# One read over two PSUM banks in place of two reads, in a three-stage attention block (one core)

## The chip, the cores and the metric

The kernel runs on one core of a Trainium2 chip. The metric is the device time of one execution in microseconds (us): lower is better. Engines are named as in the profile: PE is TensorE's matmul side and PEld its weight loads, DVE is VectorE, ACT is ScalarE, POOL is GpSimd, SP issues most DMAs. PSUM is the memory that TensorE writes to. All buffers named p... here lie in it, one bank being 512 float32 numbers of each of 128 partitions.

## The reference, cut to what matters

```python
h = _L0_tok_ref(x, L0_tok_W, L0_tok_b)            # 36 patches of 768 values per image -> 256
h = concatenate([h, txt], axis=1)                 # 36 + 128 = 164 tokens, 32 samples
h = h + _L0_attn_ref(_layernorm(h), W_Q, W_K, W_V)        # causal, one head of 256
h = h + _L0_ffn_ref(_layernorm(h), g_info, W_qkv, W_proj, b_proj)

# _L0_ffn_ref: all 32 x 164 tokens are ONE sequence of the batch dimension used above;
# 16 heads of 16, per sample:
logits = einsum('bqhd,bkhd->bhqk', q * scale, k)
a_pos = softmax(where(key_mask_pos, logits, -inf)); a_neg = softmax(where(key_mask_neg, logits, -inf))
x_pos, x_neg = a_pos @ v, a_neg @ v
# 5 register tokens take the mean of both, each other token the one of its own class
out = concatenate([reg_out, tok_out]) @ W_proj + b_proj
```

The second attention is what the change touches: for each of 32 samples, 16 heads, 164 keys and 169 query columns (164 and the 5 registers a second time, for the second class).

## The kernel before, in words

`first_phase` does the patches, the first attention and the projections q and k of the second one, and takes about the first half of the time. `second_phase` does the second attention. It is a hand-written pipeline over samples: `run_steps` emits 36 steps, of which steps 8 to 31 are a loop of four steps per turn. Step t works on the scores "a" of sample t (lag 0), on the scores "b" and exponentials of sample t-2 (lag 2), on the sums of samples t-2 and t-3, and on the output of samples t-3 and t-4. Each engine runs its own list in the order written, and semaphores tie the lists together.

A sample has 16 heads in 8 sets of two (`NSETS`). For each set TensorE makes two score matrices, six matmuls each: "a" (queries as rows, 3 blocks of 164 columns) for the row maxima, and "b" (keys as rows, 3 blocks of 169 columns) for the exponentials. Set i goes to bank i % 2 of `pA` (for a: of i ^ 1) and of `pB`. VectorE reads the maxima out of `pA` into `mx` (`a_max`, L1348), ScalarE the exponentials out of `pB` into `em` (`e_set`, L1289).

TensorE's list has four bursts per step, `BURSTS`, of two sets each: (0,1), (2,3), (4,5), (6,7). Here they are called b01, b23, b45 and b67, and max23 or exp23 is what reads the sets of b23. Between the bursts stands other work. After b01: `pv_group` twice (em times values, into `pO`, L1175), `max_rows` (a transpose of the negated maxima into `pX`, L1186), and, ahead of these, in steps of odd number `project(2)` (L1232). After b23: `c1_first` and `c1_tail` (transposes of `os_`, L1195 and L1202). After b45: `pv_group` and `c2` (L1211). After b67: `pv_group`, with `project(0)` ahead of it in steps of even number and `project(1)` behind it in steps of odd number (L1232).

Each set waits for the banks that it overwrites, and this is the place around the change:

```python
need(pe, s["a_max"], NG * n + i - 1)      # waits_a: maxima of set i-2 have been read
need(pe, s["e_ready"], NG * n + i - 1)    # waits_b: exponentials of set i-2 have been read
```

So the first set of a burst waits for the first read of the burst before, and the second set for the second.

Other links: `denominators` (L1357) and `norm` (L1366) on VectorE stand after the maxima of set 3 and need c1; `c2` needs norm; `of_copy` (ScalarE, L1283) needs c2; `registers` (POOL, L980) needs of_copy; `project(0)` needs registers. `mt_copy` (L1270) and `os_copy(1)` (L1277) on ScalarE stand after the exponentials of set 1 and feed c1. Step 0 and 1 have no "b" (TensorE does value projections, L144, beside "a"), steps 32 and 33 no "a". ScalarE's function table for the exponential is loaded once, ahead of the first exponential, in step 2.

Of the kernel before, what the change touches and what calls it, by code (L numbers as in the profile page):

```python
# [7 lines left out]
ALU = mybir.AluOpType  # L8
ACT = mybir.ActivationFunctionType
AX_X = mybir.AxisListType.X  # L10

B, D = 32, 256
NTOK, NTXT = 36, 128
T = NTOK + NTXT
PATCH = 768
H, DH, REG = 16, 16, 5
P = 128
# [4 lines left out]
TQ = T + REG  # L23
# [26 lines left out]
def need(eng, sem, count):  # L50

    if not isinstance(count, int) or count > 0:
        eng.wait_ge(sem, count)
# [7 lines left out]
def run_steps(eng, stages, first, loop_from, loop_to, last, unroll):  # L61

    def one(step, t, u):
        for lag, total, emit in stages:
            if t is not None and (lag + total <= loop_from or lag >= loop_to):
                continue
            if t is None:  # L70
                n = step - lag
                if 0 <= n < total:
                    emit(n, n % unroll, n // unroll)
            else:
                emit(t * unroll + (u - lag), (u - lag) % unroll, t + (u - lag) // unroll)

    for step in range(first, loop_from):
        one(step, None, 0)
    with eng.Fori(loop_from // unroll, loop_to // unroll) as t:
        for u in range(unroll):  # L80
            one(None, t, u)
    for step in range(loop_to, last):
        one(step, None, 0)
# [48 lines left out]
def values_out(nc, vall, p, first, tails, done):  # L132

    if first is not None:
        nc.scalar.activation(vall[:, p, 0:2, :].rearrange("p b d -> p (b d)"), first, ACT.Copy, scale=1 / UP).then_inc(done, 1)
    if tails is not None:
        nc.scalar.activation(vall[0:PT, p, 2, :], tails[0:PT, 0:D], ACT.Copy, scale=1 / UP).then_inc(done, 1)
# [689 lines left out]
def second_phase(nc, block, first, keep, scratch, consts16, out):  # L827
# [3 lines left out]
    with ExitStack() as ctx:  # L831
        def sb(name, shape, dt=F32):
            return ctx.enter_context(nc.sbuf_tensor(name, shape, dt))

        def sem(name):
            return ctx.enter_context(nc.semaphore(name))

        def ps(name, shape):
            return ctx.enter_context(nc.psum_tensor(name, shape, F32))
# [5 lines left out]
        mx = [sb(f"mx{j}", [P, 3 * NSETS]) for j in range(2)]  # L845
        mh = [sb(f"mh{j}", [P, 3 * NSETS], F16) for j in range(2)]
        mr = [sb(f"mr{j}", [3 * NSETS, P], F16) for j in range(2)]
        em = sb("em", [P, NSETS, 3 * TQ])
# [11 lines left out]
        ext, rng, dd = (sb(m, [4 * H, 2]) for m in ("ext", "rng", "dd"))  # L860
        g2, gd = sb("g2", [2, 1]), sb("gd", [2, 2])

        pA = [ps(f"pA{j}", [P, 512]) for j in range(2)]
        pB = [ps(f"pB{j}", [P, 512]) for j in range(2)]
        pO = ps("pO", [P, 2, 512])
        pX = ps("pX", [P, 2, 512])
        pM16 = pX[:, 1, :].bitcast(F16)
# [10 lines left out]
        s = {n: sem(n) for n in names}  # L878
# [8 lines left out]
        NG = NSETS  # L887
# [5 lines left out]
        LOOP = (8, 32)  # L893
        NSTEP = 36
# [355 lines left out]
        @block.scalar  # L1250
        def _(act):
            def v_evac(i):

                act.wait_ge(v_out, i + 2)
                values_out(nc, vall, VORDER[i], *VBANKS[(i + 1) % 2], va_ready)

            def late_v(i):
                def emit(n, k, half):
                    if i < VLATE[n]:
                        v_evac(VEARLY + sum(VLATE[:n]) + i)  # L1260
                return emit

            for p in range(2, VEARLY):
                v_evac(p)

            def mt_copy(n, k, half):
                act.wait_ge(s["mt_done"], n + 1)
                if not isinstance(n, int) or n >= 2:
                    act.wait_ge(ld_shift[(k - 2) % 4], 64 * (half + 1 if k >= 2 else half))
                nc.scalar.activation(mr[k % 2][:, :], pM16[0:3 * NSETS, 0:P], ACT.Copy).then_inc(s["mt_evac"], 1)  # L1270

            def os_copy(i):

                def emit(n, k, half):
                    act.wait_ge(s["pv_done"], 4 * n + 2 * i + 2)
                    need(act, s["c1_done"], 2 * n)
                    nc.scalar.activation(os_[:, i::2, :], pO[:, i, 0:2 * TQ].rearrange("p (a t) -> p a t", a=2),  # L1277
                                         ACT.Copy).then_inc(s["os_ready"], 1)
                return emit

            def of_copy(n, k, half):
                act.wait_ge(s["c2_done"], n + 1)
                nc.scalar.activation(of[k % 2][:, 0:KC * TQ], pX[:, 0, 0:KC * TQ], ACT.Copy).then_inc(s["of_copied"], 1)  # L1283

            def e_set(i):
                def emit(n, k, half):
                    act.wait_ge(s["b_done"], NG * n + i + 1)
                    need(act, s["pv_done"], 4 * (n - 1) + 2 * (i // 4) + 1 + i % 2)
                    nc.scalar.activation(em[:, i, :], pB[i % 2][:, 0:3 * TQ], ACT.Exp).then_inc(s["e_ready"], 1)  # L1289
                return emit  # L1290

            between = {1: [(1, B, mt_copy), (3, B, os_copy(1))], 5: [(3, B, of_copy)], 7: [(2, B, os_copy(0))]}
            for i in range(max(VLATE)):
                between.setdefault((3 * i + 2) * NG // (3 * max(VLATE)), []).append((0, 2, late_v(i)))
            run_steps(act, [stage for i in range(NG) for stage in [(2, B, e_set(i))] + between.get(i, [])], 0, *LOOP, NSTEP, 4)

        @block.vector
        def _(dve):
# [41 lines left out]
                        dve.memset(pB[j][GAP * m + 32:GAP * m + 64, 2 * TQ:3 * TQ], 0.0).then_inc(s["b_clear"], 1)  # L1340

            def a_max(i):
                def emit(n, k, half):
                    first = i ^ 1
                    dve.wait_ge(s["a_done"], NG * n + i + 1)
                    if i == 0:
                        need(dve, s["mh_ready"], n - 1)
                    dve.tensor_reduce(mx[k % 2][:, 3 * first:3 * first + 3], pA[first % 2][:, 0:3 * T].rearrange("p (u t) -> p u t", t=T),  # L1348
                                      AX_X, ALU.max).then_inc(s["a_max"], 1)
                return emit  # L1350

            def denominators(i):
                def emit(n, k, half):
                    r = QTAIL if i else P
                    dve.wait_ge(s["c1_done"], 2 * n + 1 + i)
                    t4 = pX[0:r, i, :].rearrange("p (h e) -> p h e", e=32)
                    dve.reciprocal(rd[0:r, i, :].rearrange("p (h a) -> p h a", a=1), t4[:, :, 16:17]).then_inc(s["rd_ready"], 1)  # L1357
                return emit
# [13 lines left out]
            def residual(part):  # L1372
                def emit(n, k, half):
# [8 lines left out]
                    else:  # L1382
# [3 lines left out]

            between = {1: [(4, B, residual(0)), (4, B, residual(2))], 3: [(3, B, denominators(0)), (3, B, norm(0)), (3, B, denominators(1)), (3, B, norm(1))],
                       7: [(3, B, residual(1))]}
            run_steps(dve, [(2, 1, clear_b)] + [stage for i in range(NG) for stage in [(0, B, a_max(i))] + between.get(i, [])], 0, *LOOP, NSTEP, 4)

# [58 lines left out]
```

## Time and profile before

| | us |
|---|---|
| median of 3 runs (lowest, highest) | 639.85 (639.56, 641.26) |
| the profiled execution: its own time | 643.61 |
| its span | 641.8 |
| TensorE's, VectorE's and ScalarE's matmul or busy time in it | 575.8, 424.1, 330.1 |
| steps 4 to 31 of the second phase, 28 steps | 252.75 |

The page of the profile gives, for each engine, its busy time and its share of the span; then the chain of work that ended last, followed back from the last instruction, with shares by engine and line ("issue" is time in which nothing shown was waited for; a name with q at its end, as ACTq, is an engine's queue handling a wait or a register). A timeline gives instructions with start, duration and count; rows with a count over 1 are instructions merged in one row. Ends of matmuls are modelled.

### The profile page before, as it was taken

The numbers are of one execution on the slowest core, as the hardware profiler recorded it, in microseconds if no ns is written. First come the engines' busy times: TensorE is split into PE (matmuls) and PEld (weight loads), VectorE is DVE, ScalarE is ACT, GpSimd is POOL, SyncE is SP. The second block draws the span as 40 slices with busy tenths as digits, with TensorE's granted clock in tenths as the row PEclk, the third lists the DMA queues.
The fourth block names the chain that finished last, engine by engine and source line by source line (L and its number), as shares of the span: only waits on it lengthen the run. The fifth ranks groups of instructions, "written<-read, shape, count | busy, mean of one in ns | idle before, by whom it ended". The sixth has DMA issues, their size and how long they took to land.

```text
span 641.8 us, 24438 instructions
## 1 busy us (share of the span) xinstructions
PE 575.8 (90%) x8737; PEld 409.3 (64%) x8737; DVE 424.1 (66%) x1084; ACT 330.1 (51%) x795; POOL 141.0 (22%) x356
## 2 busy tenths in 40 slices
PE   4776999999999999979398999999999999999996
PEld 3654777777777777657265666666666666666663
DVE  0247778878888878752045777777777777777732
ACT  0016445655466664542125666565666666565662
POOL 4010112121121120113201233322322233322320
PEclk9979899999999999989787999999999999999999
DMA  6741188899999998887331223222222222222100
GB/s 226 217 132 30 51 111 110 126 129 120 117 113 139 139 100 105 106 109 89 55 46 47 60 90 91 83 72 82 88 67 74 69 88 88 78 68 86 55 18 29
DMA packets 83834, 59.39 MB, mean 93 GB/s; under 512 B 61152, under 2 KB 73056, under 8 KB 83784
## 3 DMA queue, kind: packets, MB, share of 16 engines
q1 hardware_dynamic: 83784, 58.72, 49.1%
q8 instruction: 32, 0.52, 0.4%
q14 instruction: 18, 0.15, 0.1%
HBM read 30.18 MB, written 23.65 MB: 84 GB/s over the span
## 4 chain that ended last, share of the span: by engine, by line
PE 67%; DVE 10%; issue 6%; ACT 5%; DMA 4%; POOL 3%; SPq 3%; DVEq 0%; ACTq 0%; POOLq 0%
PE pO L1175 13%; PE pP L411 10%; PE pX L1232 8%; PE pB L1131 6%; PE pV L411 3%; PE pS L411 3%; PE pP L381 3%; PE pT L418 3%; PE pX L1195 3%; PE pX L1211 3%; PE pA L1131 2%; DVE mx L1348 2%; ACT os L1277 2%; PE pX L1202 2%; PE pB L144 1%
## 5 line engine op out<-in xcount | busy, mean ns | idle before, releaser
L1348 DVE TENSOR_REDUCE mx<-pA 128x3 f32<-128x492 f32 x256 | 159.2, 663 | 91.9 <-PE pA L1131 91.0
L1289 ACT ACTIVATE em<-pB 128x507 f32<-128x507 f32 x256 | 137.9, 589 | 40.3 <-PE pB L1131 40.3
L1175 PE MATMUL pO<-em,vm 128*32 128x169 f32 x2048 | 95.1, 315 | 1.1 <-issue 0.3
L1131 PE MATMUL pA<-ks,qs 50*64 50x164 f16 (+1 forms) x1536 | 85.8, 241 | 11.0 <-DMA ks<-class_rows 11.0
L1131 PE MATMUL pB<-qs,ks 51*64 51x169 f16 (+1 forms) x1536 | 87.3, 242 | 5.0 <-issue 2.5
L1131 PEld LDWEIGHTS pB<-qs,ks 51*64 51x64 f16 (+1 forms) x1536 | 54.5, 104 | 38.5 <-issue 38.3
L1175 PEld LDWEIGHTS pO<-em,vm 128*32 128x32 f32 x2048 | 58.4, 110 | 27.0 <-issue 16.1
L411 PE MATMUL pP<-x2t,wqk 128*128 128x328 f16 x384 | 59.5, 305 | 4.6 <-DVE x2t L773 2.7
L1131 PEld LDWEIGHTS pA<-ks,qs 50*64 50x64 f16 (+1 forms) x1536 | 53.2, 106 | 13.0 <-issue 13.0
L1232 PE MATMUL pX<-wp,of 128*128 128x256 f32 (+2 forms) x256 | 53.4, 397 | 3.1 <-POOL of L980 2.3
L411 PEld LDWEIGHTS pP<-x2t,wqk 128*128 128x128 f16 x384 | 35.6, 98 | 25.5 <-issue 5.9
L349 POOL TENSOR_SCALAR ve<-mv 128x3 f32<-128x3 f32 x32 | 6.3, 196 | 193.0 <-DVE mv L720 192.8
L1277 ACT ACTIVATE os<-pO 128x338 f32<-128x338 f32 x64 | 28.4, 444 | 26.5 <-PE pO L1175 26.0
L411 PE MATMUL pV<-wvs,x1t 128*128 128x256 f16 (+2 forms) x384 | 40.7, 278 | 0.0
L1232 PEld LDWEIGHTS pX<-wp,of 128*128 128x128 f32 (+2 forms) x256 | 29.4, 156 | 16.8 <-POOL of L980 6.2
L381 PE MATMUL pP<-wt,xi 128*128 128x256 f32 x108 | 30.6, 448 | 8.5 <-DMA xi<-xt 5.0
L619 ACT ACTIVATE qsq<-pP 128x656 f32<-128x656 f32 x16 | 11.5, 717 | 50.3 <-PE pP L411 50.3
L411 PEld LDWEIGHTS pV<-wvs,x1t 128*128 128x128 f16 (+2 forms) x384 | 31.5, 102 | 7.5 <-issue 3.6
L980 POOL TENSOR_TENSOR of<-of 128x10 f32<-128x10 f32 x32 | 6.7, 209 | 133.3 <-ACT of L1283 133.3
L381 PEld LDWEIGHTS pP<-wt,xi 128*128 128x128 f32 x108 | 24.1, 229 | 13.5 <-DMA xi<-xt 5.0
L418 PE MATMUL pT<-con,x 128*128 128x128 f32 (+1 forms) x192 | 26.5, 274 | 6.6 <-DVE x L725 6.6
L1366 DVE SCALAR_TENSOR_TENSOR on<-pX,con,rd 128x256 f32<-128x256 f32 x64 | 30.7, 480 | 2.3
(171 smaller groups left out, 992.9 us busy)
## 6 DMA issues: line engine op xcount, KB each, us to landing
q_stack<-qhl SPq DMA_DIRECT2D x96, 84.5 KB, 4.0
k_stack<-khl SPq DMA_DIRECT2D x96, 82.0 KB
qs<-q_stack SPq DMA_DIRECT2D x58, 132.0 KB
ks<-k_stack SPq DMA_DIRECT2D x58, 128.1 KB
vall<-x2t SPq DMA_DIRECT2D x15, 328.0 KB
out<-ot SPq DMA_DIRECT2D x16, 256.0 KB
xi<-xt SPq DMA_DIRECT2D x9, 384.0 KB, 4.8
h<-txt SPq DMA_DIRECT2D x16, 184.0 KB
```

Source lines behind the costliest of these rows:

```text
L381: mm = pe.matmul(pP[:, n % 2, 0:D], xi[n % 3][:, c, :], wt[:, c, :], start=(c == 0), stop=(c == KE - 1))
L411: mm = pe.matmul(dst, lhs(i, c), rhs(j, c), start=(m == 0), stop=(m == len(terms) - 1), skip_group_check=True)
L418: mm = pe.transpose(pT[:, c, j * P:j * P + w], x[0:w, j, c * P:(c + 1) * P], ident[0:w, 0:w])
L1131: mm = pe.matmul(bank[c][GAP * m:GAP * m + w, u * rw:(u + 1) * rw], left[k][at:at + rows, slot * lw + c0:slot * lw + c0 + w], right[k][at: ...
L1175: mm = pe.matmul(pO[32 * q:32 * q + 32, turn // 2, (turn % 2) * TQ:(turn % 2 + 1) * TQ], vm[k][:, part * VP + 17 * h:part * VP + 17 * h + ...
L1195: mm = pe.transpose(pX[:, 0, a * P:(a + 1) * P], os_[:, a, 0:P], ident)
L1211: mm = pe.transpose(pX[:, 0, c * TQ + c0:c * TQ + c0 + P], on[:, i, c * P:(c + 1) * P], ident)
L1232: mm = pe.matmul(dst, of[b][:, c * TQ + t:c * TQ + t + w], wp[:, c, :], start=(c == 0), stop=(c == KC - 1))
L1277: nc.scalar.activation(os_[:, i::2, :], pO[:, i, 0:2 * TQ].rearrange("p (a t) -> p a t", a=2), ACT.Copy).then_inc(s["os_ready"], 1)
L1289: nc.scalar.activation(em[:, i, :], pB[i % 2][:, 0:3 * TQ], ACT.Exp).then_inc(s["e_ready"], 1)
L1348: dve.tensor_reduce(mx[k % 2][:, 3 * first:3 * first + 3], pA[first % 2][:, 0:3 * T].rearrange("p (u t) -> p u t", t=T), AX_X, ALU.max).th ...
L1366: dve.scalar_tensor_tensor(out=on[0:r, i, :].rearrange("p (h d) -> p h d", h=H), in0=t4[:, :, 0:16], scalar=con[0:r, C_HALF + i:C_HALF + i ...
```

## The change

`pA` and `pB` become views of two tensors of two banks each, `both_a` and `both_b`. VectorE's two maxima instructions of a burst become one over both banks (984 numbers of each partition in place of twice 492), ScalarE's two exponentials become one (1014 in place of twice 507). Each waits until both sets of the burst are written, and adds 2 to its semaphore when it ends. TensorE's list and its waits are unchanged.

```diff
-        pA = [ps(f"pA{j}", [P, 512]) for j in range(2)]
-        pB = [ps(f"pB{j}", [P, 512]) for j in range(2)]
+        both_a, both_b = ps("both_a", [P, 2, 512]), ps("both_b", [P, 2, 512])
+        pA, pB = ([both[:, j, :] for j in range(2)] for both in (both_a, both_b))
...
-            def e_set(i):
+            def e_sets(i):
+
                 def emit(n, k, half):
-                    act.wait_ge(s["b_done"], NG * n + i + 1)
-                    need(act, s["pv_done"], 4 * (n - 1) + 2 * (i // 4) + 1 + i % 2)
-                    nc.scalar.activation(em[:, i, :], pB[i % 2][:, 0:3 * TQ], ACT.Exp).then_inc(s["e_ready"], 1)
+                    act.wait_ge(s["b_done"], NG * n + i + 2)
+                    need(act, s["pv_done"], 4 * (n - 1) + 2 * (i // 4) + 2)
+                    nc.scalar.activation(em[:, i:i + 2, :], both_b[:, :, 0:3 * TQ], ACT.Exp).then_inc(s["e_ready"], 2)
...
-            run_steps(act, [stage for i in range(NG) for stage in [(2, B, e_set(i))] + between.get(i, [])], 0, *LOOP, NSTEP, 4)
+            run_steps(act, [stage for i in range(NG) for stage in ([(2, B, e_sets(i - 1))] if i % 2 else []) + between.get(i, [])], 0, *LOOP, NSTEP, 4)
...
             def a_max(i):
+
                 def emit(n, k, half):
-                    first = i ^ 1
-                    dve.wait_ge(s["a_done"], NG * n + i + 1)
+                    dve.wait_ge(s["a_done"], NG * n + i + 2)
                     if i == 0:
                         need(dve, s["mh_ready"], n - 1)
-                    dve.tensor_reduce(mx[k % 2][:, 3 * first:3 * first + 3], pA[first % 2][:, 0:3 * T].rearrange("p (u t) -> p u t", t=T),
-                                      AX_X, ALU.max).then_inc(s["a_max"], 1)
+                    dve.tensor_reduce(mx[k % 2][:, 3 * i:3 * i + 6].rearrange("p (c u) -> p c u", c=2), both_a[:, :, 0:3 * T].rearrange("p c (u t) -> p c u t", t=T),
+                                      AX_X, ALU.max).then_inc(s["a_max"], 2)
                 return emit
...
-            run_steps(dve, [(2, 1, clear_b)] + [stage for i in range(NG) for stage in [(0, B, a_max(i))] + between.get(i, [])], 0, *LOOP, NSTEP, 4)
+            run_steps(dve, [(2, 1, clear_b)] + [stage for i in range(NG) for stage in ([(0, B, a_max(i - 1))] if i % 2 else []) + between.get(i, [])], 0, *LOOP, NSTEP, 4)
```

VectorE's list in one step of the loop, from the maxima of b23 to those of b45, with the semaphores that each row waits for. Before:

```order
L1348 TENSOR_REDUCE mx<-pA 128x3 [waits a_done]
L1345 REGISTER_ALU
L1348 TENSOR_REDUCE mx<-pA 128x3 [waits a_done]
L1355 ISA
L1357 RECIPROCAL rd<-pX 128x16 [waits c1_done]
L1366 SCALAR_TENSOR_TENSOR on<-pX,con,rd 128x256 [waits c2_done,rd_ready]
L1355 REGISTER_ALU
L1357 RECIPROCAL rd<-pX 41x16 [waits c1_done]
L1366 SCALAR_TENSOR_TENSOR on<-pX,con,rd 41x256 [waits c2_done,rd_ready]
L1345 REGISTER_ALU
L1348 TENSOR_REDUCE mx<-pA 128x3 [waits a_done]
```

VectorE's list at the same place, after the change:

```order
L1349 TENSOR_REDUCE mx<-both_a 128x6 [waits a_done]
L1356 ISA
L1358 RECIPROCAL rd<-pX 128x16 [waits c1_done]
L1367 SCALAR_TENSOR_TENSOR on<-pX,con,rd 128x256 [waits c2_done,rd_ready]
L1356 REGISTER_ALU
L1358 RECIPROCAL rd<-pX 41x16 [waits c1_done]
L1367 SCALAR_TENSOR_TENSOR on<-pX,con,rd 41x256 [waits c2_done,rd_ready]
L1346 REGISTER_ALU
L1349 TENSOR_REDUCE mx<-both_a 128x6 [waits a_done]
```

Two reads have become one, and the six instructions between max23 and max45 stand as they stood. ScalarE's list around the first exponentials (step 2). Before:

```order
L137 ACTIVATE vall<-pB 100x256
L135 ACTIVATE vall<-pO 128x512 [waits v_out]
L137 ACTIVATE vall<-pO 100x256
L1289 ACT_TABLE_LOAD
L1289 ACTIVATE em<-pB 128x507 [waits b_done] x2
L1270 ACTIVATE mr<-pX 24x128 [waits mt_done]
L1289 ACTIVATE em<-pB 128x507 [waits b_done] x6
```

ScalarE's list at the same place, after the change:

```order
L137 ACTIVATE vall<-both_b 100x256
L135 ACTIVATE vall<-pO 128x512 [waits v_out]
L137 ACTIVATE vall<-pO 100x256
L1290 ACT_TABLE_LOAD [waits b_done]
L1290 ACTIVATE em<-both_b 128x1014
L1270 ACTIVATE mr<-pX 24x128 [waits mt_done]
L1290 ACTIVATE em<-both_b 128x1014 [waits b_done] x3
```

## Rows read from the trace of the kernel before

**Rows 1.** The page: shares of the chain by engine.
```profile
PE 67%; DVE 10%; issue 6%; ACT 5%; DMA 4%; POOL 3%; SPq 3%; DVEq 0%; ACTq 0%; POOLq 0%
```

**Rows 2.** Busy times, steps 4 to 31: PE, PEld, DVE, ACT, POOL, then PE's clock.
```profile
361.56:614.31 252.75, 238.41 (x5072) 162.49 (x5076) 190.42 (x378) 156.04 (x336) 72.25 (x169) 1.00 0.26 77
```

**Rows 3.** Groups of instructions, shapes apart, VectorE: busy us, mean ns, idle before.
```profile
L1348 DVE TENSOR_REDUCE mx<-pA 128x3 f32<-128x492 f32 x256 | 159.2, 663 | 91.9 <-PE pA L1131 91.0
...
L773 DVE TENSOR_TENSOR x1t<-pT,x1t 128x512 f16<-128x512 f32 x16 | 11.0, 690 | 2.4 <-ACT x1t L601 2.4
...
L773 DVE TENSOR_TENSOR x1t<-pT,x1t 128x144 f16<-128x144 f32 x16 | 4.8, 298 | 0.0
```

**Rows 4.** Timeline of VectorE, an odd step: start us, us, instruction.
```profile
427.20 1.25 DVE L1348 TENSOR_REDUCE mx<-pA 128x3 f32<-128x492 f32 x2 [1.28 <-PE pA L1131]
...
429.40 0.48 DVE L1366 SCALAR_TENSOR_TENSOR on<-pX,con,rd 41x256 f32<-41x256 f32 x1
429.80 1.23 DVE L1348 TENSOR_REDUCE mx<-pA 128x3 f32<-128x492 f32 x2
```

**Rows 5.** Timeline of TensorE, the same step.
```profile
426.88 0.23 PE L1131 MATMUL pA<-ks,qs 50*41 50x164 f16 x1
...
427.10 0.23 PE L1131 MATMUL pA<-ks,qs 50*41 50x164 f16 x2
...
430.27 0.66 PE L1211 MATMUL pX<-con,on 128*128 128x128 f32 x4
...
431.18 0.26 PE L1131 MATMUL pA<-ks,qs 50*64 50x164 f16 x2
...
431.36 0.23 PE L1131 MATMUL pA<-ks,qs 50*41 50x164 f16 x1
```

**Rows 6.** Timelines of VectorE, then TensorE, an even step.
```profile
415.75 1.25 DVE L1348 TENSOR_REDUCE mx<-pA 128x3 f32<-128x492 f32 x2 [1.18 <-PE pA L1131]
417.63 1.25 DVE L1348 TENSOR_REDUCE mx<-pA 128x3 f32<-128x492 f32 x2 [0.31 <-PE pA L1131]
420.16 2.62 DVE L1348 TENSOR_REDUCE mx<-pA 128x3 f32<-128x492 f32 x4
...
417.14 0.26 PE L1131 MATMUL pB<-qs,ks 51*64 51x169 f16 x2
418.11 0.63 PE L1195 MATMUL pX<-con,os 128*128 128x128 f32 x4 [0.34 <-ACT os L1277]
422.04 0.43 PE L1232 MATMUL pX<-wp,of 128*64 128x256 f32 x2
```

**Rows 7.** The chain in order of time, at two transposes L1186.
```profile
417.25 0.02 issue
417.27 0.04 ACT mr L1270
...
426.84 0.04 ACTq L1269
426.88 0.05 issue
```

**Rows 8.** Step 2: the chain, then TensorE's and ScalarE's timelines.
```profile
344.42 0.35 PE pB L1131 x2
345.13 0.68 DVE mx L1348
345.98 0.35 PE pB L1131 x2
352.26 0.28 PE pB L1131 x2
...
345.12 0.34 PE L1131 MATMUL pA<-ks,qs 50*41 50x164 f16 x1
...
342.85 1.28 ACT L1289 ACT_TABLE_LOAD   x1
345.09 1.08 ACT L1289 ACTIVATE em<-pB 128x507 f32<-128x507 f32 x2 [0.95 <-PE pB L1131]
```

## The prediction, made before the changed kernel was run

> **What bounds the kernel now.** I read the page first, for which engine carries the chain [rows 1]. TensorE makes 67% of the chain, VectorE 10%, ScalarE 5%. So the two engines whose work is cut are not the bound. Then the busy times by stretch: in steps 4 to 31 TensorE works 238.41 of 252.75 us, with VectorE at 190.42 and ScalarE at 156.04 [rows 2]. Shorter reads can only pay where TensorE waits for one. Then the timelines of a step, since the change also moves when a read may start and when a bank comes free. There the reader is to look at one pair of numbers each time: when a read ends, and when the set that waits for it starts.
>
> In odd steps TensorE waits inside b67. Max4 and max5 run from 429.80 to 431.03 behind norm [rows 4], and set 7 starts at 431.18, 0.15 later [rows 5]. It is VectorE's queue that sets this moment: max2 starts when set 2 is written (427.20), then max3, two reciprocals, two norms and the maxima of b45 follow with nothing between [rows 4]. In even steps the same queue is as late (four maxima from 420.16) [rows 6], but project(0) starts only at 422.04, because it comes by c2, of_copy and POOL, so b67 lies beside that way. ScalarE's exponentials appear on the chain nowhere in the loop. The reader should therefore take VectorE's queue from max23 to max45, and then b67, as the place of the change.
>
> **The merged read's length, D.** One read of 492 numbers takes 0.663 us. An operation of VectorE out of PSUM in two sizes gives 0.690 for 512 and 0.298 for 144, or 1.065 ns for each further number [rows 3]. So D = 0.663 + 492 x 0.001065 = 1.19 us. Bounds: no fixed part at all, 984 x 0.001065 = 1.05; two whole reads, 1.33. Two reads behind each other take 1.25 or 1.23 now [rows 4], since they overlap, so the merging saves about 0.05 us, not 0.14. I take 1.19, the value nearest to rows of the same engine and memory.
>
> The Trainium skill, page "VectorE: DVE Perf Modes", section "The TRN2 errata", gives 120 + N cycles at 0.96 GHz for a read out of PSUM: 637 ns for 492, where the trace has 663, and 1,150 ns for 984. It speaks for the change, as one fixed part goes. By it D would be 1.15 and the sum 2.9 us smaller.
>
> **What the merging adds.** Three things, each wherever a read is waited for.
> 1. The read starts when the second set is written. Its last matmul starts at 427.10, that of the first set at 426.88, so 0.22 later [rows 5].
> 2. The wait stands in the queue by itself. Where such a separate wait ended last, ScalarE's copy began 0.02 + 0.04 + 0.05 = 0.11 after the transpose ended (426.82 to 426.93); where the wait was carried by the instruction, 0.02 after [rows 7]. Bounds 0 and 0.09, I take 0.08. Where the wait was long met, as for max45 behind norm, I take nothing.
> 3. The first set of the next burst now waits for the whole read. Before, set 6 could run beside max5.
>
> **Odd steps.** Max23 starts 0.22 + 0.08 later and ends at 427.20 + 0.30 + 1.19 = 428.69, against 428.45: everything behind it in the queue is 0.24 late. Norm ends at 429.88 + 0.24 = 430.12 [rows 4], still 0.15 ahead of c2's start at 430.27 [rows 5], so c2 isn't moved. Max45 is 0.24 later and 1.19 instead of 1.23, so it ends at 431.03 + 0.24 - 0.04 = 431.23. Then the 0.15 of response, and a whole burst where before only set 7 was left. Set 7 took from 431.18 to 431.36 + 0.23 = 431.59, or 0.41 [rows 5], and with the 0.22 between sets a burst takes 0.63. So b67 ends at 431.23 + 0.15 + 0.63 = 432.01, where it ended at 431.59. Cost: 0.42 us. In letters, (0.30 + D - 1.25) + (D - 1.23) + 0.22 = 2D - 1.96.
>
> **Even steps.** Here max01 counts as well. It starts at 415.75 + 0.30, ends at 417.24, and b23 can start at 417.39 instead of 417.14 [rows 6]: 0.25 late. This wait is new. Queued behind it are b23 and c1; c1 starts at 418.11, when os_copy is done, and b23 now ends at 418.02, so c1 is just not moved. But max23 starts 0.25 + 0.30 later and, 0.06 shorter, ends 0.49 later than max3 did, and max45, from 420.16, ends at 420.16 + 0.49 + 1.19 = 421.84. With 0.15 and 0.63 b67 ends at 422.62. Project(0) stood at 422.04 [rows 6] and is behind b67 in TensorE's list. The way by norm, c2 and POOL can be late by no more than the queue's 0.49, so it doesn't decide. Cost 0.58 us. In letters, 3D - 2.99.
>
> **Count.** These costs fall in steps 3 to 31: 15 odd, 14 even. 15 x (2D - 1.96) + 14 x (3D - 2.99) = 72D - 71.3, or 14.4 us at D = 1.19. Bounds 4.3 (D = 1.05) and 24.5 (D = 1.33).
>
> **Step 2.** TensorE is at the lower of its two clock levels there (a 164-column matmul takes 0.34, not 0.23) [rows 5, 8], and the bursts follow each other with little between. The table load ran 342.85 to 344.13, while ScalarE had nothing to do; now it waits for b01. B01 starts at 344.42 and its last matmul ends at 345.46, so a burst takes 1.04 [rows 8]. The load starts at 345.46 + 0.17 = 345.63 and ends at 346.91, the merged exponential takes at most what two take now, 1.08, and b23 starts 0.17 behind it (the gap from max0's end at 345.81 to 345.98) at 348.16, against 345.98: 2.2 late. From there to step 3's b01 there are three bursts, each followed by 0.17 + D + 0.17, or 2.57 us each, which ends at 355.9, where it was 352.26 [rows 8]. So 3.6 us, of which 1.2 come from the load. The load's real end is bounded by its distance to the first exponential, 2.24 us [rows 8]; with that end the step costs 4.6. Without any load cost it is 2.4.
>
> The Trainium skill, page "ScalarE: Activation LUTs", section "What ACT_TABLE_LOAD costs", says 1,283 ns and then 1,380 ns of drain, 2.66 us in all. The 1,283 agrees with the trace (1.28), the total does not, as the exponential started 2.24 after the load's start. By the page's total step 2 would cost 5.0.
>
> **At nothing.** Steps 0 and 1: between bursts stand value projections of 1 us and more, and VectorE is idle ahead of most reads. Steps 32 and 33: no maxima, and each exponential ends beside pv_group or a projection. The exponentials of the loop: ScalarE is 62% busy [rows 2], and a read that starts 0.3 later and is 0.05 shorter ends before VectorE's of the same burst; if this cover went, at 0.3 us for each of 30 steps, it would be 9 us. Mh and its DMAs start later by 0.5, with a step to spare.
>
> **Sum.** 14.4 + 3.6 = 18.0 us. Against the profiled execution's own 643.61 (span 641.8) that gives 661.6. It lies 3.76 above the median of the runs, so in the median I expect 639.85 + 18.0 = 657.9. A difference of less than 0.3%, 1.9 us, would not be told from no change.
>
> **Rivals.**
> - *The gap is smaller* (644 to 652): D near 1.05 to 1.10, or the separate wait free, which takes 0.08 off each odd and 0.16 off each even step, 3.4 us. For it: two reads behind each other need only 0.59 more for the second [rows 4]. Against: VectorE is idle ahead of max01 and max23, so each pays its full length.
> - *The gap is larger* (663 to 670): crossing banks costs a second start, D = 1.33, giving 24.5 + 4.6; or the lower clock lasts one step longer, some 3 us. No row shows a read over two banks.
> - *Hidden*: b67 in odd steps is taken by some slack behind it, and only step 2 costs (641 to 644). For it: TensorE idles 14.3 us in the 28 steps [rows 2]. Against: pv_group follows b67 at once.
> - *Faster.* VectorE's queue from max23 to max45 is what TensorE waits for, and the change takes two reads out of it. From D below 0.98 in odd and 1.00 in even steps, b67 would end earlier than now. At D = 0.90 the loop gains 6.5 us and step 2 loses 3.6: 637. Against: that is less than the time of the numbers alone.
> - The instructions do merge; that the change does nothing at all is excluded.
>
> **Chances.** As reckoned (652 to 663) 0.60; smaller gap 0.18; larger 0.11; hidden 0.05; faster 0.06. The forecast is the likeliest, 657.9. The range 646 to 665 leaves out the hidden and the faster case, the lowest part of the smaller and the upper half of the larger, 0.18 in all. Faster by over 0.3%: 0.06. Within 0.3%: 0.03, the lower part of "hidden". Slower by over 0.3%: 0.91.
>
> **What would show it.** In the profile of the changed kernel: 128 maxima of 1.19 us; in the loop TensorE idle ahead of the first matmul of b67, with VectorE as the releaser, and no idle time inside a burst; the 28 steps from 252.75 to about 266.7; in step 2 the load behind b01, and about 11.4 us from its b01 to step 3's where it was 7.84. The prediction is wrong if D differs by 0.1 (7 us), if reads start sooner than 0.3 behind where they did, or if project(0) in even steps still starts ahead of b67's new end.

## The result, and the profile after

The changed kernel takes 668.03 us (median of 4 runs, 665.82 to 670.27) against 639.70 for the kernel before beside it, a ratio of 1.0438 with the interval 1.0398 to 1.0479. By that ratio it is slower by 28.0 us, where 18.0 was forecast, and lies above the range. The profiled execution took 667.42, its span is 665.6.

The page after, shares of the chain by engine, as in [rows 1]:

```profile
PE 66%; DVE 13%; issue 7%; DMA 4%; ACT 3%; SPq 3%; POOL 3%; DVEq 1%; ACTq 0%; POOLq 0%
```

VectorE has gone from 10% to 13% although its reads are shorter in sum. Busy times of the same 28 steps, 4 to 31, with the columns of [rows 2]:

```profile
362.77:638.10 275.33, 250.28 (x5085) 165.76 (x5086) 180.00 (x267) 153.99 (x224) 72.75 (x170) 1.00 0.23 71
```

The next step's first burst stands in the chain from 637.77, so the 28 steps take 637.77 - 362.77 = 275.0 us against 252.75. The change took 10 us of work from VectorE (190.42 to 180.00) and the steps became 22.3 us longer. The granted clock is 1.00 in both. TensorE's matmul time rose by 12 us although it makes the same matmuls (the counts of the two traces differ by 13 in 5,085); ends of matmuls are modelled, and I don't read this as more work. The groups of the page after (busy us, mean ns, idle before):

```profile
L1349 DVE TENSOR_REDUCE mx<-both_a 128x6 f32<-128x984 f32 x128 | 150.9, 1179 | 135.7 <-PE both_a L1131 128.7
L1290 ACT ACTIVATE em<-both_b 128x1014 f32<-128x1014 f32 x128 | 130.1, 1016 | 85.1 <-PE both_b L1131 75.4
...
L1131 PE MATMUL both_b<-qs,ks 51*64 51x169 f16 (+1 forms) x1536 | 95.3, 241 | 24.5 <-DVE mx L1349 13.1
...
L1131 PEld LDWEIGHTS both_b<-qs,ks 51*64 51x64 f16 (+1 forms) x1536 | 57.7, 103 | 67.6 <-issue 67.0
```

The read's length came as reckoned, 1.179 us. The row that the forecast did not look at is the last, the weight loads of the bursts. The same row of the page before:

```profile
L1131 PEld LDWEIGHTS pB<-qs,ks 51*64 51x64 f16 (+1 forms) x1536 | 54.5, 104 | 38.5 <-issue 38.3
```

Idle time ahead of these loads, put down to "issue", went from 38.5 to 67.6 us. To see where, I followed one even step. Its b01 starts at 441.18, that of the step of [rows 6] at 415.25, so it stands 25.93 us later. (It is step 12, and that of [rows 6] is step 10.) Timeline of VectorE after:

```profile
442.06 1.18 DVE L1349 TENSOR_REDUCE mx<-both_a 128x6 f32<-128x984 f32 x1 [1.25 <-PE both_a L1131]
...
444.48 1.18 DVE L1349 TENSOR_REDUCE mx<-both_a 128x6 f32<-128x984 f32 x1 [0.91 <-PE both_a L1131]
...
446.94 1.17 DVE L1349 TENSOR_REDUCE mx<-both_a 128x6 f32<-128x984 f32 x1
```

TensorE's matmuls in the same step, b01 to project(0):

```profile
441.18 0.26 PE L1131 MATMUL both_b<-qs,ks 51*64 51x169 f16 x2
...
441.58 0.24 PE L1131 MATMUL both_b<-qs,ks 51*36 51x169 f16 x2
...
443.41 0.26 PE L1131 MATMUL both_b<-qs,ks 51*64 51x169 f16 x2 [0.28 <-DVE mx L1349]
...
443.92 0.26 PE L1131 MATMUL both_b<-qs,ks 51*64 51x169 f16 x2
...
444.10 0.23 PE L1131 MATMUL both_a<-ks,qs 50*41 50x164 f16 x1
444.34 0.63 PE L1195 MATMUL pX<-con,os 128*128 128x128 f32 x4
...
445.82 0.26 PE L1131 MATMUL both_b<-qs,ks 51*64 51x169 f16 x2 [0.41 <-DVE mx L1349]
...
448.25 0.26 PE L1131 MATMUL both_b<-qs,ks 51*64 51x169 f16 x2
...
448.79 0.26 PE L1131 MATMUL both_b<-qs,ks 51*64 51x169 f16 x2
...
448.97 0.23 PE L1131 MATMUL both_a<-ks,qs 50*41 50x164 f16 x1
449.19 1.08 PE L1232 MATMUL pX<-wp,of 128*64 128x256 f32 x8
```

b01 did not have to stop: from 441.18 to the end of the row at 441.58 it takes 0.64 us. b23 waited for the maxima, and from its first matmul at 443.41 to its last, 444.10 + 0.23 = 444.33, it takes 0.92; b67 takes 0.95. The second set of b23 starts 0.51 after the first, where the forecast had 0.22. "Stop" means here that TensorE's list had to stop at a wait. The matmuls ahead of it may still be ending then: b67 starts 0.14 after the end of the maxima (446.94 + 1.17 = 448.11), and c2 ends at 448.24. TensorE's weight loads show the pause itself:

```profile
443.38 0.14 PEld L1131 LDWEIGHTS both_b<-qs,ks 51*64 51x64 f16 x2 [0.51 <-issue]
...
443.89 0.14 PEld L1131 LDWEIGHTS both_b<-qs,ks 51*64 51x64 f16 x2 [0.27 <-issue]
...
448.76 0.14 PEld L1131 LDWEIGHTS both_b<-qs,ks 51*64 51x64 f16 x2 [0.31 <-issue]
```

So a burst after a stop pauses between its two sets, though nothing that the profile names holds it. Over the stretch 380 to 600 us, some 90 bursts, the median burst takes 0.82 us after and 0.63 before (worked out from the timelines; the means are 0.784 and 0.69). In one and the same trace the difference goes with the stop and not with the place in the program: in steps of odd number b23 follows project(2) without a stop, with the same instructions between its sets, and takes 0.63 to 0.64 (in steps 8 to 31), in steps of even number 0.82 to 0.96.

Step 2, from the chain after in order of time (compare [rows 8]):

```profile
340.92 0.26 PE both_b L1131 x2
...
341.89 1.28 ACT L1290
...
343.18 1.03 ACT em L1290
344.21 0.29 issue
344.50 0.35 PE both_b L1131 x2
...
345.70 1.20 DVE mx L1349
...
347.03 0.35 PE both_b L1131 x2
...
352.05 0.35 PE both_b L1131 x2
```

The table load has moved behind b01, as reckoned, and b01 to b01 takes 11.13 us. The exponential starts at 343.18, 1.29 after the load does. The Trainium skill, page "ScalarE: Activation LUTs", section "What ACT_TABLE_LOAD costs", gives 1,283 ns and 1,380 ns of drain; the 1,283 agrees, a drain between load and first exponential is not there in this trace, and the measurement decides.

### The profile page after: what moved, and what is told of

It reads as the page before. It is cut to its first block, busy times and chain, and to the rows that moved or that the text cites. A ratio compares the mean times of both kernels' runs of the same rounds, so it can differ in the third digit from the quotient of the medians.

```text
span 665.6 us, 23980 instructions
## 1 busy us (share of the span) xinstructions
PE 587.2 (88%) x8737; PEld 412.8 (62%) x8737; DVE 412.8 (62%) x956; ACT 327.6 (49%) x667; POOL 141.0 (21%) x356
## 4 chain that ended last, share of the span: by engine, by line
PE 66%; DVE 13%; issue 7%; DMA 4%; ACT 3%; SPq 3%; POOL 3%; DVEq 1%; ACTq 0%; POOLq 0%
PE pP L411 10%; PE both_b L1131 10%; PE pO L1175 10%; PE pX L1232 8%; DVE mx L1349 6%; PE pV L411 4%; PE pS L411 3%; PE pP L381 3%; PE pT L418 3%; PE both_a L1131 2%; PE pX L1211 2%; PE pX L1195 2%; PE pV L481 1%; PE both_b L144 1%; DMA con<-consts 1%
## 5 line engine op out<-in xcount | busy, mean ns | idle before, releaser
L1349 DVE TENSOR_REDUCE mx<-both_a 128x6 f32<-128x984 f32 x128 | 150.9, 1179 | 135.7 <-PE both_a L1131 128.7
L1290 ACT ACTIVATE em<-both_b 128x1014 f32<-128x1014 f32 x128 | 130.1, 1016 | 85.1 <-PE both_b L1131 75.4
L1131 PE MATMUL both_b<-qs,ks 51*64 51x169 f16 (+1 forms) x1536 | 95.3, 241 | 24.5 <-DVE mx L1349 13.1
L1131 PE MATMUL both_a<-ks,qs 50*64 50x164 f16 (+1 forms) x1536 | 93.6, 242 | 9.5 <-DMA ks<-class_rows 9.4
L1131 PEld LDWEIGHTS both_b<-qs,ks 51*64 51x64 f16 (+1 forms) x1536 | 57.7, 103 | 67.6 <-issue 67.0
L1131 PEld LDWEIGHTS both_a<-ks,qs 50*64 50x64 f16 (+1 forms) x1536 | 53.1, 105 | 11.4 <-issue 11.3
```

Of the source, the lines that this page charges most:

```text
L1131: mm = pe.matmul(bank[c][GAP * m:GAP * m + w, u * rw:(u + 1) * rw], left[k][at:at + rows, slot * lw + c0:slot * lw + c0 + w], right[k][at: ...
L1290: nc.scalar.activation(em[:, i:i + 2, :], both_b[:, :, 0:3 * TQ], ACT.Exp).then_inc(s["e_ready"], 2)
L1349: dve.tensor_reduce(mx[k % 2][:, 3 * i:3 * i + 6].rearrange("p (c u) -> p c u", c=2), both_a[:, :, 0:3 * T].rearrange("p c (u t) -> p c u ...
```

## The experiments

Each kernel was timed beside the kernel before, whose medians lay near 639 us. "Over before" is the ratio less one, times 639; its interval is 1.6 to 2.8 us to either side. A difference between two changed kernels is one of these figures less the other, so it is good to 2 to 4 us, and what is smaller than that is not shown by the times alone.

**Either engine alone.** Of the changed kernel, ScalarE's two reads are put back; then, in another kernel, VectorE's.

```diff
-act.wait_ge(s["b_done"], NG * n + i + 2)
-nc.scalar.activation(em[:, i:i + 2, :], both_b[:, :, 0:3 * TQ], ACT.Exp).then_inc(s["e_ready"], 2)
+act.wait_ge(s["b_done"], NG * n + i + 1)
+nc.scalar.activation(em[:, i, :], pB[i % 2][:, 0:3 * TQ], ACT.Exp).then_inc(s["e_ready"], 1)
```

> Only VectorE's two maxima are merged; ScalarE keeps two exponentials, each with its own release. Theory A (maxima decide: in the loop TensorE waits for them alone, and a burst that starts right at such a wait takes 0.92 us instead of 0.63, since TensorE's queue has to handle waits and counters between the two sets only then): the changed kernel less the table load of step 2, so 26 to 28 us over the kernel before, about 666. Theory B (the stretched bursts come from both engines reading over two banks at once, or from the exponentials' late release): half of the loss or less, below 655.

Measured: 663.92 us, ratio 1.0382 (1.0344 to 1.0420), 24.4 over before.

```diff
-dve.wait_ge(s["a_done"], NG * n + i + 2)
-... both_a[:, :, 0:3 * T] ... .then_inc(s["a_max"], 2)
+dve.wait_ge(s["a_done"], NG * n + i + 1)
+... pA[first % 2][:, 0:3 * T] ... .then_inc(s["a_max"], 1)
```

> Only ScalarE's two exponentials are merged; VectorE keeps two maxima. Theory A: in the loop no exponential is waited for, so only step 2 pays for the table load that now waits for b01: 2 to 2.5 us over the kernel before, about 642. Theory B: 10 us or more over it.

Measured: 664.22 us, 1.0392 (1.0355 to 1.0430), 25.0 over before. This is a plain miss. Each merging alone costs nearly what both cost together. The chain of the kernel with merged exponentials alone, in the steady part:

```profile
439.87 1.02 ACT em L1290
440.89 0.38 issue
441.27 0.26 PE both_b L1131 x2
```

TensorE starts 0.38 after the exponential's end; after maxima it starts 0.13 to 0.14 later in step 2 above (345.70 + 1.20 to 347.03). In the even step shown above, the merged maxima end at 442.06 + 1.18 = 443.24 and would let b23 go at about 443.40. The merged exponential in the changed kernel (timeline of ScalarE):

```profile
442.01 1.02 ACT L1290 ACTIVATE em<-both_b 128x1014 f32<-128x1014 f32 x1 [1.08 <-PE both_b L1131]
```

It ends at 443.03, and 0.38 on is 443.41. In this step the two gates open at the same moment, and one would be as bad as both.

The 0.38 need not be ScalarE's. In TensorE's list the wait for the exponentials stands ahead of that for the maxima (`waits_b`, then `waits_a`). When the maxima come last, that one wait is left; when the exponentials come last, the other wait is still to be handled, and in the loop a register operation ahead of it. The gaps go with this: 0.04 from POOL to `project(0)`, whose matmul carries its wait; 0.13 to 0.18 behind the maxima in the loop; 0.23 to 0.24 in most steps from ScalarE's `os_` copy to c1, with one wait behind; 0.29 behind an exponential in step 2, where counts are constants and need no register; 0.38 in the loop. No run has the two waits in the other order, so the cause is argued.

**Start late, or release late, with separate reads.** Two kernels made from the one before. In the first each read waits until both sets of its burst are written; in the second each burst waits until both reads of the burst before are done.

```diff
-dve.wait_ge(s["a_done"], NG * n + i + 1)
+dve.wait_ge(s["a_done"], NG * n + (i | 1) + 1)    # and b_done alike
```

> The kernel before with its separate reads, but both reads of a burst wait until both sets are written. The late start alone, without the whole-burst release and without separate wait instructions. By the terms of the forecast: max23 and all behind it 0.22 us later, so 0.22 in odd steps, 0.12 in even ones, 0.4 for each of three bursts in step 2: 5 + 1.2 = 6 us over the kernel before, about 646. If the late start were the larger part of the loss it would be 15 us or more; if there is slack, below 2.

Measured: 646.16 us, 1.0108 (1.0064 to 1.0152), 6.9 over before.

```diff
-need(pe, s["a_max"], NG * n + i - 1)
+need(pe, s["a_max"], NG * n + (i & ~1))    # and e_ready alike
```

> The kernel before with four separate reads, each started as before, but the first set of a burst waits until both reads of the burst before have ended: the late release alone. Theory A (whole burst behind the last maximum, at 0.92 us since TensorE's queue has run empty): odd steps 431.03 + 0.15 + 0.92 = 432.10 against 431.59, 0.5 us; even steps 421.39 + 0.15 + 0.92 = 422.46 against 422.04, 0.4 us; step 2 about 2 us: 15 us over the kernel before, about 654. Theory C (the late start makes the loss, the release little): below 4 us.

Measured: 650.70 us, 1.0183 (1.0150 to 1.0215), 11.7 over before, where 15 were expected with bursts of 0.92; here they take 0.73. Late release is the dearer half, and late start alone is no explanation of the loss.

**One pair of waits for a burst.** The changed kernel; TensorE waits ahead of the first set only. The second set's waits ask for no more than the first's have seen, so no order of work changes: what goes is two waits and, in the loop, one or two register operations between the sets (`pe_turn` counts TensorE's turns, and no engine waits for it). In the built program each wait of b23, b45 and b67 has a register operation ahead of it in two of the loop's four steps (two between the sets), only that of the maxima in the other two (one), and the second set of b01 has none.

```diff
-need(pe, s["a_max"], NG * n + i - 1)
-pe.sem_inc(s["pe_turn"], 1)
+if i % 2 == 0:
+    need(pe, s["a_max"], NG * n + i - 1)
+    pe.sem_inc(s["pe_turn"], 1)      # and e_ready alike
```

> The changed kernel, but TensorE waits (and bumps its counter semaphore) only ahead of the first set of a burst; with merged reads the second set's waits are met by the same release. Theory A (handling between the sets stretches a burst that follows a stop): bursts back to about 0.65 us, 0.25 to 0.3 us off b23 and b67 of even steps and 0.1 to 0.2 off b67 of odd ones, 8 to 10 us below the changed kernel, about 659. Theory B (the stretch belongs to the merged reads or to the matmuls): as the changed kernel within 2 us, about 667.

Measured: 656.04 us, 1.0257 (1.0220 to 1.0295), 16.4 over before and 11.6 under the changed kernel. TensorE's timeline, a burst that stopped for the maxima and what follows it:

```profile
440.33 0.26 PE L1133 MATMUL both_b<-qs,ks 51*64 51x169 f16 x2 [0.27 <-DVE mx L1351]
...
440.58 0.24 PE L1133 MATMUL both_b<-qs,ks 51*64 51x169 f16 x2
...
440.73 0.23 PE L1133 MATMUL both_a<-ks,qs 50*41 50x164 f16 x1
...
441.08 0.63 PE L1197 MATMUL pX<-con,os 128*128 128x128 f32 x4
```

It stops in the same way, but the second set comes 0.25 after the first and the burst takes 0.63. The median burst is 0.63 again, the mean 0.639. TensorE still stops at the waits, so it is the instructions between the sets that make the pause.

**Counts of one.** The changed kernel; a merged read adds 1 instead of 2, so that its wait rides on it again, and the counts that others wait for are halved. Beside it, the same with one pair of waits for a burst.

```diff
-... .then_inc(s["a_max"], 2)
+... .then_inc(s["a_max"], 1)
-need(pe, s["a_max"], NG * n + i - 1)
+need(pe, s["a_max"], NG // 2 * n + i // 2)    # e_ready and the others alike
```

> The changed kernel with one count for each merged read instead of two, and the waits' numbers halved to match: the wait is then carried by the read itself and the table load of step 2 no longer waits for b01. By the terms of the forecast: 0.08 us for each waited read (43 of them, 3.4 us) and 1.2 us for the load: 4 to 5 us below the changed kernel, about 663. If the separate wait cost nothing, 1.2 below.

> The changed kernel with both: one count for each merged read, and TensorE's waits ahead of the first set of a burst alone. If the two are independent, the sum of their gains, 12 + 4.6: about 651, still 12 us over the kernel before, which is then the price of starting late and releasing late by itself.

Measured: 656.71 us, 1.0277 (1.0243 to 1.0312), 17.7 over before, for the first; 651.69 us, 1.0194 (1.0163 to 1.0225), 12.4, for the second. The first gave 10 us back where some 5 were expected. In this kernel the waits of both sets ask for the same number, and then the built program has no register operation between the sets, only the two waits. That is a second thing changed, and its own experiment follows.

ScalarE's timeline of the first, at step 2:

```profile
338.48 1.28 ACT L1290 ACT_TABLE_LOAD   x1
340.81 1.02 ACT L1290 ACTIVATE em<-both_b 128x1014 f32<-128x1014 f32 x1 [1.05 <-PE both_b L1131]
```

The load is back ahead of b01, where it costs nothing.

**The same number, count of two.** The changed kernel, where the waits of both sets ask for the same count, the burst's own.

```diff
-need(pe, s["a_max"], NG * n + i - 1)
+need(pe, s["a_max"], NG * n + (i & ~1))    # and e_ready alike
```

> The changed kernel, in which both sets of a burst wait for the same count instead of two different ones that the same release meets. Nothing else moves, but TensorE's queue no longer computes a second number in a register between the two sets. Theory A (what stands between the two sets in TensorE's queue stretches a burst that follows a stop: two waits and one register operation): bursts from 0.82 to 0.92 us down to 0.73, as in the kernels with one number per burst so far, and 5 to 7 us below the changed kernel, about 662. Theory D (the gain of the kernel with one count came from the waits carried by the reads alone): no change, 667.

Measured: 663.79 us, 1.0378 (1.0353 to 1.0402), 24.2 over before, 3.8 under the changed kernel. So the register operations between the sets are worth 3.8, and the count of two (separate waits, late table load) 24.2 - 17.7 = 6.5 with two waits a burst and 16.4 - 12.4 = 4.0 with one. The late release experiment above had the same number twice, so it is to be compared with this kernel and not with the changed one.

**Late release with one pair of waits, and late start with late release.** Both with separate reads. The first also takes its banks as views of two tensors, as the changed kernel does.

```diff
-need(pe, s["a_max"], NG * n + i - 1)
+if i % 2 == 0:
+    need(pe, s["a_max"], NG * n + i)    # the burst as a whole, and e_ready alike
```

> Four separate reads started as before, late release, and TensorE's waits ahead of the first set alone. Theory A: bursts at 0.63 instead of 0.73, 0.1 us off each burst that follows a stop, so 3 to 5 us below the kernel with late release alone: about 647, and the pure price of the late release, 8 us over the kernel before.

Measured: 645.95 us, 1.0087 (1.0057 to 1.0117), 5.6 over before. The same release with two pairs of waits cost 11.7. So the waits between the sets cost 6.1 here, and it is not the merging that makes them dear.

> Four separate reads, which wait for the whole burst and release the whole burst: everything that the change does to the order of things, without a merged read and with waits carried by the reads. If the parts add, 7 + 11.6 = 18.6 us over the kernel before. Against the merged kernel with one count (17.7 over) this tells what the shorter read itself is worth: by 0.05 us per pair and 43 waited reads 2 us, so this one at about 658.5.

Measured: 663.12 us, 1.0374 (1.0345 to 1.0403), 23.9 over before. The parts alone give 6.9 + 11.7 = 18.6, so 5.3 appear only when both are there; this was not expected. Four separate reads lose nearly as much as the changed kernel does, so reading over two banks at once is not needed for the loss. From here the merging of the reads itself is the step to the kernel with counts of one: 17.7 - 23.9 = -6.2. One long read in place of two does save time, three times the 2 us expected. (That expectation took 0.05 us a pair for 43 waits; by the forecast's own letters 72 pairs are waited for, and at 1.25 - 1.18 = 0.07 each that is an estimate of 5.0.) What had to be given up for it costs four times as much.

**A shorter wait for c1.** The kernel before, where ScalarE copies `os_` ahead of `mr`, as c1 is held up by that copy [rows 6].

```diff
-between = {1: [(1, B, mt_copy), (3, B, os_copy(1))], ...
+between = {1: [(3, B, os_copy(1)), (1, B, mt_copy)], ...
```

> The kernel before, with ScalarE's os_copy(1) ahead of mt_copy. In both kinds of step c1 waits for os_copy(1), which stands behind mt_copy although its own input is ready before max_rows: TensorE idles 0.3 to 0.45 us there. Without that wait c1 follows b23 directly, 0.2 to 0.35 us earlier in each of 29 steps, if VectorE's queue (max23 to max45) does not take it back: 3 to 8 us below the kernel before, about 634. If VectorE's queue decides, no change.

Measured: 638.06 us (median of 10 runs), 0.9983 (0.9968 to 0.9997), 1.1 under before, which by the bound of 0.3% is no difference. Its chain still passes the copy:

```profile
430.77 0.46 ACT os L1277
431.24 0.24 issue
431.48 0.63 PE pX L1195 x4
```

No kernel of this study beats the one before by more than that.

**The bill.** Each line is one of the steps above.

| step | us over before |
|---|---|
| late start and late release, separate reads | +23.9 |
| two reads become one, counts of one | -6.2, giving 17.7 |
| counts of two: separate waits, table load behind b01 | +6.5, giving 24.2 |
| register operations between the sets | +3.8, giving 28.0 |

The lengths of the bursts in the stretch 380 to 600 us go with what stands between the sets:

| kernel | between the sets | burst, median / mean us |
|---|---|---|
| before | two waits, one or two register operations (b01: none) | 0.63 / 0.69 |
| late start alone | the same | 0.64 / 0.741 |
| changed | the same | 0.82 / 0.784 |
| VectorE alone; ScalarE alone | the same | 0.82 / 0.786 each |
| late release; both late | two waits | 0.73 / 0.705; 0.73 / 0.708 |
| counts of one; the same number | two waits | 0.73 / 0.700; 0.73 / 0.706 |
| one pair of waits; with counts of one; with late release | nothing | 0.63 / 0.639; 0.63 / 0.638; 0.63 / 0.635 |

The changed kernel alone shows the same ladder. Of its bursts behind a stop, those with two register operations between the sets take 0.91 to 0.95 in steps 12 to 31, those with one 0.82 to 0.85, and five of the ten in steps 4 to 7, whose counts are constants and need none, 0.73 to 0.74. The other five there take 0.87 to 0.89, and why stays open.

The kernel before has the same instructions between its sets as the changed one and is not slowed at the median. Most of its bursts start without a gap behind the matmuls ahead of them, and so do the unslowed ones of the changed kernel. I read this as the waits being handled beside older matmuls.

## Why the prediction was wrong, point by point

**Which step failed.** It is the term "a whole burst takes 0.63". That length was put together from set 7's 0.41 and the 0.22 between sets [rows 5]. The 0.22 is of a b23 that TensorE's list had reached ahead of time, and the 0.41 of a single set, with no second set's waits inside. The change makes bursts wait for the last read, and a burst whose first set starts from a stop took 0.82 to 1.01 in the loop (0.92, 0.92 and 0.95 in the even step shown). The sign in the list of what would be seen, "no idle time inside a burst", was wrong too: the weight loads idle 0.27 and 0.31 between the sets. With the two waits gone the kernel loses 16.4 us, not 28.0, so this pause is worth 11.6, and the forecast without it (18.0) is 1.6 above what is left, which the intervals can't tell from nothing.

**How it spreads.** In the even step max01 came at 442.06 (forecast 441.98) and b23 at 443.41 (443.32), both within 0.1. Then b23 took 0.92 and not 0.63. That moved c1, which "is just not moved" in the forecast, to 444.34 (before: 418.11 + 25.93 = 444.04), max23 to 0.37 behind its forecast (444.48, not 444.11), and b67 to 0.33 behind. B67 then took 0.95. So it ends, and project(0) begins, 0.65 later than reckoned: 0.33 from ahead, nearly all of it b23's length, and 0.32 from b67's own. The step from 441.18 to 450.91, b01 to b01, takes 9.73 against 8.51 in the forecast's step 10. Against step 12 of the kernel before (8.70) it is 1.03, for the forecast's 0.58. In the odd step just before, only b67 counts, and 10.03 against 9.53 is 0.50, for the forecast's 0.42. Over the 14 even and 14 odd steps the means are 0.98 and 0.60 (worked out from the timelines).

**The terms.**
- *D.* Forecast 1.19 us, measured 1.179. By the Trainium skill, page "VectorE: DVE Perf Modes", section "The TRN2 errata", it would be 1.15 (an estimate from its 120 + N cycles); the trace lies between the two, nearer to the forecast. D = 1.33, the way in which the forecast let the loss be larger, is excluded, as are the shorter lengths.
- *Step 2.* Forecast about 11.4 us, measured 11.13 (before 7.84). Of the load, 1.28 shows on the chain. This step was right. Two things went unforeseen. B01 ran at the upper clock level (0.26 for its rows) and took 0.89, not 1.04, which is half of the difference. And the bursts behind a stop took 1.04 to 1.05 at the lower level (0.35 for a row), like those of the kernel before, so that with two waits and no register operation between the sets the pause does not show there.
- *Step 3.* Its cost was put at an odd step's 0.42; it was 10.72 - 9.30 = 1.42. In b01 of this step TensorE is at the lower clock level in both kernels. Its b23 is at the upper level before (its first row, at 354.98, takes 0.26) and begins at the lower after (355.53, 0.35). From b01 to b23 it takes 3.48 us after and 2.79 before, which is 0.69 of it. I did not test this one.
- *28 steps.* Forecast 266.7, measured 275.0. Of the 10.0 us missed, 8.3 lie here, 1.0 in step 3, -0.3 in step 2. The last 1.0 is the remainder, which I can't place: step 2 begins at 344.42 in the trace before and at 340.92 in that after, so the two profiled executions differ by more than that ahead of the change.
- *The separate wait.* Forecast 0.08 each, 3.4 in the loop, and 1.2 for the load: 4.6. Counts of one without other change measure 4.0 with one pair of waits and 6.5 with two. Right within what the intervals allow.
- *Merging saves little.* Forecast 0.05 for a pair. It is 0.07: 1.25 became 1.18, and the shorter reads are worth 6.2 in all.
- *"At nothing: the exponentials."* Wrong as a reading, without showing in the sum. The forecast compared when the two reads end. What counts is when TensorE can start, and behind a merged exponential that took 0.29 to 0.42, behind merged maxima 0.09 to 0.18. The forecast named what a lost cover would cost, 0.3 for each of 30 steps. With VectorE as late anyway, ScalarE's merging adds 28.0 - 24.4 = 3.6, table load included, which the intervals can hardly tell from nothing; but exponentials merged alone cost 25.0, where the forecast's cover says next to nothing.
- *Mechanism.* With one pair of waits and counts of one, nothing is left but D, the late start and the late release. The forecast's letters give for it: 14.4 + 3.6 less D's change (72 x 0.01 = 0.7), less separate waits (3.4) and load (1.2), or 12.7. Measured 12.4 (10.4 to 14.4 by its interval). The account of starts and releases holds where a burst takes 0.63; that it meets to 0.3 is luck.

**The rivals.** The time fell in the place of "the gap is larger" (663 to 670), at 0.11, but by neither of its two ways: D was 1.18, and the lower clock, though it did last into b23 of step 3, is worth at most the 1.0 that step 3 misses. "Hidden", "smaller" and "faster" are excluded by the time, and by the waits ahead of b67 in the loop.

**What stays open.** Why late start and late release together cost 5.3 more than their sum. That more bursts then start from a stop fits the burst lengths, but was only argued; and the 5.3 is not far outside the intervals. Nor did I separate how much of the pause is one wait and how much the other, or try the two waits of a set in the other order.

## What to carry to other kernels

Before two reads are made one, ask what the second buffer was for: here it let half a burst run beside the second read, and losing that (23.9 with the late start, the pauses of two waits included) cost four times what the longer read saved (6.2). When a change turns a wait that was long met into one that TensorE stops at, take the length of the work behind it from rows of work that starts from a stop, and look at the idle time between the weight loads; waits and register operations in the middle of a group of matmuls then cost time, so one pair ahead of the group should do. And look up what a count larger than 1 does to the instruction that carries it, and compare engines by when the waiting engine can start, not by when they end: what its list still holds behind the wait comes on top.

## What the runs showed of the hardware that was not expected

- Two waits and one or two register operations between two groups of six pairs of matmuls cost nothing at the median while TensorE's list runs ahead (burst 0.63). When the first group starts from a stop, two waits alone give 0.73, with one register operation 0.82 to 0.85, with two 0.91 to 0.95, so some 0.1 us for each register operation. The Trainium skill, page "TensorE: Matmul & The Clock Gate", section "Part 2: What happens when you issue a matmul", tells that the sequencer goes on to the next instruction without waiting for the array to drain, so that the next matmul is already queued. This fits the bursts of 0.63. The traces here add that behind an unmet wait that lead is gone.
- From the end of the releasing instruction to TensorE's first matmul it took 0.04 us where the matmul carries its wait (POOL to `project(0)`), 0.09 to 0.18 in the changed kernel where one separate wait comes last (maxima), and with exponentials merged alone 0.29 with another wait behind it and 0.38 to 0.42 with a register operation besides. That this makes the difference is argued, as above.
- A read over two banks has no second start: 1.179 us for 984 numbers against 0.663 for 492, and the exponential takes 1.016 for 1,014.
- The first exponential followed its table load at once, 1.29 us after the load's start.
